# A fused graph-attention block in 33 groups, two of them of half size, instead of 32 equal groups

### What does this kernel compute?

```python
Wh = h @ W
Whc = Wh.reshape(B, C, k, Fd)                    # k = 64
e = leaky(jnp.squeeze(Whc @ a, -1), 0.2)
scores = jax.nn.softmax(blocks * e[..., :, None], axis=-1)
out = jnp.einsum('bcij,bcjf->bcif', scores, Whc)
y = leaky(out @ W1 + b1, 0.01)
y = leaky(y @ W2 + b2, 0.01)
z = y @ W3 + b3 + out
z = layernorm(z) * ln_g + ln_b
x = layernorm(x + z)
```

### What does the change do?

The list of group sizes becomes 2, then 31 times 4, then 2 tiles; offsets into x, adj and out, the counts that semaphores wait for, and the extent of every instruction follow the size. GpSimd normalises all tiles of a group but the last one, so one tile of a small group. Where the first norm of group g and the second norm of group g-1 share an instruction, it is split in two if their sizes differ. The order of the steps in every engine's loop is as it was, and the loop makes one pass more.

```diff
-GROUPS = B * N // ROWS
-GPB = N // ROWS
-BG = ROWS // BLK
+SIZES = [2] + [TG] * 31 + [2]
+GROUPS = len(SIZES)
+FIRST_TILE = [sum(SIZES[:g]) for g in range(GROUPS + 1)]
+BPB = N // BLK
...
+def tiles(g):
+    return SIZES[g]
+
+
+def norms(g):
+
+    if real(g) and real(g - 1) and tiles(g) == tiles(g - 1):
+        return [(slice(0, 2), tiles(g))]
+    return [(slice(k, k + 1), tiles(g - k)) for k in range(2) if real(g - k)]
...
 def wait_half(eng, sem, g, half):
 
-    eng.wait_ge(sem, 2 * g + half + 1)
+    if g >= 0:
+        eng.wait_ge(sem, FIRST_TILE[g] // 2 + half + 1)
+
+
+def wait_halves(eng, sem, g):
+
+    if g >= 0:
+        eng.wait_ge(sem, FIRST_TILE[g + 1] // 2)
...
-                    for s in range(TG - 1):
+                    for s in range(tiles(g) - 1):
                         last = pool.tensor_scalar(o[g % RING][:, s, :], r[g % RING][:, s, :],
...
             def newton_1(g):
                 if real(g) or real(g - 1):
-                    k = norms(g)
                     wait(dve, y0_made, g)
                     wait(dve, var1_copied, min(g, GROUPS - 1))
-                    wait(dve, mv_made, g - 1, 2)
-                    V.scalar_tensor_tensor(pair(half_ps[g % 2])[:, k, :], stat(g, 1)[:, k, :], EPS,
-                                           y0[g % 2][:, k, :], op0=ALU.add, op1=ALU.mult).then_inc(half_made, 1)
+                    wait_halves(dve, mv_made, g - 1)
+                    for k, n in norms(g):
+                        last = V.scalar_tensor_tensor(pair(half_ps[g % 2])[:, k, 0:n], stat(g, 1)[:, k, 0:n], EPS,
+                                                      y0[g % 2][:, k, 0:n], op0=ALU.add, op1=ALU.mult)
+                    last.then_inc(half_made, 1)
...
             def scaled_z(g, half):
-                if real(g):
+                if real(g) and 2 * half < tiles(g):
...
             def layer_1(g):
                 if real(g):
                     wait(pe, sx_made, g)
-                    T.matmul(y1_ps[:, :], WW1[:, :], sx[g % 2][:, :], start=True, stop=True).then_inc(l1_done, 1)
+                    n = tiles(g) * P
+                    T.matmul(y1_ps[:, 0:n], WW1[:, :], sx[g % 2][:, 0:n], start=True, stop=True).then_inc(l1_done, 1)
...
             def z_of_sx(g):
                 if real(g):
-                    wait(pe, r_made, g - 3, 2)
-                    T.matmul(z_ps[g % 3][:, :, :], ones[:, :], each_tile(b3_rows), start=True, stop=False)
-                    for s in range(TG):
+                    wait_halves(pe, r_made, g - 3)
+                    n = tiles(g)
+                    T.matmul(z_ps[g % 3][:, 0:n, :], ones[:, :], each_tile(b3_rows, n), start=True, stop=False)
+                    for s in range(tiles(g)):
                         T.matmul(z_ps[g % 3][:, s, :], sx[g % 2][:, s * P:(s + 1) * P], Wc[:, :], start=False, stop=False)
```

More of the change, by code:

```diff
@@ L167, in load_xe @@
                     for t in range(2):
-                        sync.dma_start(xe[g % RING][BLK * t:BLK * t + BLK, :, :],
+                        sync.dma_start(xe[g % RING][BLK * t:BLK * t + BLK, 0:tiles(g), :],
                                        half_rows_of(g, t)).then_inc(xe_loaded[g % RING], 16)
@@ L174, in load_adj @@
                     for t in range(2):
-                        sync.dma_start(at[g % RING][BLK * t:BLK * t + BLK, :, :],
+                        sync.dma_start(at[g % RING][BLK * t:BLK * t + BLK, 0:tiles(g), :],
                                        blocks_of(g, t)).then_inc(adj_loaded[g % RING], 16)
@@ L181, in load_x @@
                     wait(sync, u_made, g - RING)
-                    sync.dma_start(xt[g % RING][:, :, :], rows_of(x_flat, g)).then_inc(x_loaded[g % RING], 16)
+                    sync.dma_start(xt[g % RING][:, 0:tiles(g), :], rows_of(x_flat, g)).then_inc(x_loaded[g % RING], 16)
             def store(g):
@@ L187, in store @@
                     wait(sync, o_act_made, g)
-                    sync.dma_start(rows_of(out_flat, g), o[g % RING][:, :, :]).then_inc(stored[g % RING], 16)
+                    sync.dma_start(rows_of(out_flat, g), o[g % RING][:, 0:tiles(g), :]).then_inc(stored[g % RING], 16)
             sync.dma_start(W_sb[:, :], W[:, :]).then_inc(wa_loaded, 16)
@@ L196, in _ @@
             for k in range(RING):
-                sync.wait_ge(stored[k], 16 * (GROUPS // RING))
+                sync.wait_ge(stored[k], 16 * len(range(k, GROUPS, RING)))
         @block.gpsimd
@@ L221, in scores @@
                     wait(pool, e_made, g)
-                    pool.tensor_tensor(score[g % 2][:, :, :], at[g % RING][:, :, :],
-                                       wide(e_lk[g % 2]), ALU.mult).then_inc(scaled, 1)
+                    n = tiles(g)
+                    pool.tensor_tensor(score[g % 2][:, 0:n, :], at[g % RING][:, 0:n, :],
+                                       wide(e_lk[g % 2], n), ALU.mult).then_inc(scaled, 1)
             def shifted_scores(g):
@@ L227, in shifted_scores @@
                     wait(pool, max_made, g)
-                    pool.tensor_tensor(score[g % 2][:, :, :], score[g % 2][:, :, :],
-                                       wide(smax[g % 2]), ALU.subtract).then_inc(shifted, 1)
+                    n = tiles(g)
+                    pool.tensor_tensor(score[g % 2][:, 0:n, :], score[g % 2][:, 0:n, :],
+                                       wide(smax[g % 2], n), ALU.subtract).then_inc(shifted, 1)
             def residual(g):
@@ L233, in residual @@
                     wait_dma(pool, x_loaded, g)
-                    pool.tensor_tensor(u[g % 4][:, :, :], xt[g % RING][:, :, :], each_tile(b_bc),
+                    n = tiles(g)
+                    pool.tensor_tensor(u[g % 4][:, 0:n, :], xt[g % RING][:, 0:n, :], each_tile(b_bc, n),
                                        ALU.add).then_inc(u_made, 1)
@@ L302, in e_sums @@
             def e_sums(g, s):
-                if real(g):
+                if real(g) and s < tiles(g):
                     wait_dma(dve, xe_loaded, g, 2)
@@ L307, in e_sums @@
                                                   accum_out=e_x[g % 2][:, s:s + 1])
-                    if s == TG - 1:
+                    if s == tiles(g) - 1:
                         tile.then_inc(e_summed, 1)
@@ L313, in maxima @@
                     wait(dve, scaled, g)
-                    V.tensor_reduce(smax[g % 2][:, :], score[g % 2][:, :, :], op=ALU.max,
+                    n = tiles(g)
+                    V.tensor_reduce(smax[g % 2][:, 0:n], score[g % 2][:, 0:n, :], op=ALU.max,
                                     axis=AX.X).then_inc(max_made, 1)
@@ L319, in exp_sums @@
                     wait(dve, exp_made, g)
-                    V.tensor_reduce(psum_[g % 2][:, :], prob[g % 2][:, :, :], op=ALU.add,
+                    n = tiles(g)
+                    V.tensor_reduce(psum_[g % 2][:, 0:n], prob[g % 2][:, 0:n, :], op=ALU.add,
                                     axis=AX.X).then_inc(sum_made, 1)
@@ L325, in inverses @@
                     wait(dve, sum_made, g)
-                    V.reciprocal(pinv[g % 2][:, :], psum_[g % 2][:, :]).then_inc(inv_made, 1)
+                    V.reciprocal(pinv[g % 2][:, 0:tiles(g)], psum_[g % 2][:, 0:tiles(g)]).then_inc(inv_made, 1)
             def first_variance(g):
@@ L331, in first_variance @@
                     wait(dve, var1_made, g)
[L332 removed]
+                    V.tensor_copy(stat(g, 1)[:, 0, 0:tiles(g)], var1[g % 2][:, 0:tiles(g)]).then_inc(var1_copied, 1)
             def second_variance(g):
                 if real(g):
[L336 to L337 removed]
+                    wait_halves(dve, mv_made, g)
@@ L352, in newton_2 @@
+                    for k, n in norms(g):
+                        last = V.scalar_tensor_tensor(pair(half_ps[g % 2])[:, k, 0:n], stat(g, 1)[:, k, 0:n], EPS,
+                                                      y0[g % 2][:, k, 0:n], op0=ALU.add, op1=ALU.mult)
+                    last.then_inc(half_made, 1)
             def newton_2(g):
                 if real(g) or real(g - 1):
-                    k = norms(g)
                     wait(dve, half_made, g)
-                    V.scalar_tensor_tensor(pair(corr_ps[g % 2])[:, k, :], pair(half_ps[g % 2])[:, k, :], -0.5,
-                                           y0[g % 2][:, k, :], op0=ALU.mult, op1=ALU.mult).then_inc(corr_made, 1)
+                    for k, n in norms(g):
+                        last = V.scalar_tensor_tensor(pair(corr_ps[g % 2])[:, k, 0:n], pair(half_ps[g % 2])[:, k, 0:n], -0.5,
+                                                      y0[g % 2][:, k, 0:n], op0=ALU.mult, op1=ALU.mult)
@@ L359, in newton_3 @@
+                    last.then_inc(corr_made, 1)
             def newton_3(g):
                 if real(g) or real(g - 1):
-                    k = norms(g)
                     wait(dve, corr_made, g)
-                    V.scalar_tensor_tensor(rstd[g % RING][:, k, :], pair(corr_ps[g % 2])[:, k, :], 1.5,
```

(53 more changed lines are left out.)

37 lines of the change are left out of this document (18 added, 19 removed).

### What does the profiler show before the change?

One profiled execution on the slowest core, in us unless ns is written; L12 is line 12 of the kernel. 1 busy time (PEld: TensorE's weight loads), 2 busy tenths in 40 slices (PEclk: granted clock), 3 DMA queues, 4 the chain that ended last, 5 costly groups with the idle time before them and its releaser, 6 DMA issues. The chain is left out here.

```text
span 190.4 us, 4537 instructions
## 1 busy us (share of the span) xinstructions
PE 171.2 (90%) x1013; PEld 127.2 (67%) x1013; DVE 160.4 (84%) x1000; ACT 161.1 (85%) x619; POOL 141.9 (75%) x243
## 2 busy tenths in 40 slices
PE   1778999999999999999999999999999999999400
PEld 1324877777777777777777787777777777777200
DVE  1543369999999999999999999999999999877771
ACT  0363799999999999999999999999999999988621
POOL 4248356588888888998888888888888888984633
PEclk9996999999999999999999999999999999999975
DMA  4699996688788766665766667666533111132113
GB/s 120 127 229 221 203 220 176 182 226 216 199 225 241 218 177 181 183 188 149 203 189 187 194 185 195 185 178 193 153 110 112 55 51 40 39 96 62 55 55 110
DMA packets 70075, 30.12 MB, mean 158 GB/s; under 512 B 20000, under 2 KB 70048, under 8 KB 70048
## 3 DMA queue, kind: packets, MB, share of 16 engines
q1 hardware_dynamic: 68752, 29.44, 58.8%
q10 hardware_dynamic: 1296, 0.40, 1.4%
HBM read 21.43 MB, written 8.39 MB: 157 GB/s over the span
## 5 line engine op out<-in xcount | busy, mean ns | idle before, releaser
L242 POOL TENSOR_SCALAR o<-r,rstd,nmr 128x128 f32<-128x128 f32 x96 | 41.9, 452 | 8.0 <-DVE nmr L369 8.0
L582 PEld LDWEIGHTS sx_ps<-pT,x 128*128 128x128 f32 x256 | 33.6, 192 | 15.9 <-issue 14.9
L234 POOL TENSOR_TENSOR u<-x,b_bc 128x512 f32<-128x512 f32 x32 | 40.8, 1275 | 0.0
L228 POOL TENSOR_TENSOR score<-score,smax 128x256 f32<-128x256 f32 x32 | 19.6, 612 | 25.0 <-DVE smax L314 24.9
L607 PE MATMUL z_ps<-W3c,y 128*128 128x128 f32 x256 | 37.0, 288 | 1.0 <-ACT y L494 1.0
L377 DVE SCALAR_TENSOR_TENSOR z_ps<-z_ps,rstd,g_bc 128x128 f32<-128x128 f32 x128 | 36.2, 351 | 0.2
L502 ACT ACTIVATE sq_junk<-z_ps 128x128 f32<-128x128 f32 x128 | 33.6, 277 | 2.0 <-PE z_ps L607 1.6
L601 PEld LDWEIGHTS z_ps<-Wc,sx 128*128 128x128 f32 x256 | 33.6, 192 | 1.5 <-issue 0.3
L607 PEld LDWEIGHTS z_ps<-W3c,y 128*128 128x128 f32 x256 | 31.0, 191 | 5.4 <-ACT y L494 2.0
L582 PE MATMUL sx_ps<-pT,x 128*128 128x128 f32 x256 | 34.1, 277 | 0.5 <-ACT pT L475 0.5
L305 DVE CUSTOM_DVE_ANT_0 e_junk<-xe,own_ps 128x128 f32<-128x128 f32 x128 | 32.9, 279 | 1.9 <-DMA xe<-in_x 1.9
(11 more groups left out here) (65 smaller groups left out, 252.1 us busy)
## 6 DMA issues: line engine op xcount, KB each, us to landing
xe<-in_x SPq DMA_DIRECT2D x64, 128.0 KB, 3.3
x<-in_x SPq DMA_DIRECT2D x32, 256.0 KB, 3.4
out<-o SPq DMA_DIRECT2D x32, 256.0 KB, 2.3
adj<-in_adj SPq DMA_DIRECT2D x64, 64.0 KB, 2.8
W_sb<-in_L_gnn_W ACTq DMA_DIRECT2D x3, 64.0 KB, 3.0
W_sb<-in_L_gnn_W SPq DMA_DIRECT2D x1, 64.0 KB, 2.5
b_bc<-in_L_gnn_b ACTq DMA_DIRECT2D x1, 64.0 KB, 4.2
b_bc<-in_L_gnn_ln_b ACTq DMA_DIRECT2D x1, 64.0 KB, 4.4
```

The costliest lines, as they stand in the source:

```text
L234: pool.tensor_tensor(u[g % 4][:, :, :], xt[g % RING][:, :, :], each_tile(b_bc), ALU.add).then_inc(u_made, 1)
L242: last = pool.tensor_scalar(o[g % RING][:, s, :], r[g % RING][:, s, :], rstd[(g + 1) % RING][:, 1, s:s + 1], nmr[g % RING][:, s:s + 1], op ...
L582: last = T.matmul(sx_ps[:, s * P:(s + 1) * P], xt[g % RING][:, s, :], pT[g % 2][:, s, :, :].rearrange("p t i -> p (t i)"), start=True, sto ...
```

### How fast was the old version?

| what | value |
| --- | --- |
| time, median of three runs | 191.61 us |
| profiled execution, its own time | 192.18 us |
| its span | 190.4 us |
| TensorE matmul busy | 171.2 us (90%) |
| VectorE busy | 160.4 us (84%) |
| ScalarE busy | 161.1 us (85%) |
| GpSimd busy | 141.9 us (75%) |
| VectorE busy from 51.4 to 100 us | 47.32 of 48.60 us |
| ScalarE busy from 51.4 to 100 us | 47.28 of 48.60 us |
| granted TensorE clock, 16 to 20 us | 0.61 |
| granted TensorE clock, 20 to 175 us | 1.00 |

### What did the forecast say?

With TensorE, VectorE and ScalarE nearly without idle time in the middle, entry and exit were taken to count: 191.6 + 3.0 (exit) - 1.4 (entry) = 193.2 us, leaned to 193.0 us, range 191.0 to 194.6.

### Did it help?

Change in run time: +1.4%.

The changed kernel takes 194.65 us (median of four, 194.22 to 195.21) against 191.76 us for the kernel before, a ratio of 1.014 with a 95% interval of 1.0109 to 1.017: it is slower by about 2.9 us. The profiled executions lie closer together, with spans of 192.2 and 190.4 us.

The account below looks back on a forecast made before the run.

Parts of the forecast that it names:

- the account of the exit: At the kernel's end: added pass 4.3 us, later easing 0.5 us, minus 0.8, 0.9 and 0.1 us: 3.0 us more.
- the entry: At the kernel's start: TensorE needs half the time for group 0's products, 1.7 us, of which 1.4 us counted as saved.
- The lift that I put on the clock: On the whole time: the sum of 193.2 us leaned to 193.0 us, as the clock rise may help a little.
- The rival that I had named for the other side: Middle limited by work, so the small group's last pass hides, costing 2 us, not 4.3: 190.7 us; chance 0.19 faster.

### Why the prediction had the direction and the account of the exit right and the size wrong

I forecast 193.0 us, 1.4 us more than the kernel before, with a range up to 194.6 us. Measured were 194.65 us at first and 195.19 us the second time, 2.9 us and 3.3 us more than the kernel before timed beside them. The direction and the account of the exit held; the entry was mis-sized, and a smaller term outside the span was put at nothing. Stretches below go by VectorE's variance copy, its first step for a group: from one copy to the next is one pass.

**The main cause of the slowdown: one more pass, of nearly full length, that the half-size groups pay back only in part.** Every engine goes through one pass per group, and in a pass its steps serve several neighbouring groups. The work in two small groups is that of one, but the passes are two. In the changed kernel's trace the added pass stands at the exit and is 4.30 us long on VectorE, from the last full group's variance copy at 179.62 us to the small group's at 183.92 us. Against it stand 1.0 us from the entry and 1.8 us behind the last copy, with 0.3 us of longer passes ahead: 1.8 us more in the span. Kernels that leave out the last two tiles agree: with the first group small and no group added the kernel took 0.6 us less than before, with the last one small 2.1 us less. One more full pass of 5.0 us and the 0.3 us outside the span bring that to 2.6 us more, an estimate that comes near the 2.9 us measured.

**Exit: forecast and found.** I had said that a whole pass of 4.3 us for the 31st full group comes in (4.30 us), that the passes ahead lengthen by 0.5 us (0.3 us), and that the small group gives back 0.8 us in VectorE's last pass, 0.9 us in GpSimd's tiles and 0.1 us in the store, 1.8 us together (1.78 us: 0.7, 0.85 and 0.2 us). With only the last group small and nothing appended (126 tiles), the last copy stood at 180.24 us against 180.34 us with a full one: halving the last group shortens nothing ahead of its own copy, as VectorE is still in the pass of the full group ahead.

**Entry: the step that failed.** I gave 1.4 us for it, as half of the products of the first group on TensorE. In the trace the second group's residual product came 1.10 us sooner and the copies in the middle 1.0 us sooner. Between the residual products of the first and the second group the halved products saved 0.93 us (4.11 us instead of 5.04). The last layer, of which I had counted half of 1.1 us, gave back 0.11 us only: behind it TensorE waited 0.24 us for ScalarE's copy of the next group. I had taken the second group's probabilities as fixed at 17.74 us, and they came at 18.18 us: GpSimd waited until 11.75 us for that group's adjacency blocks to land, where before it started on them at 11.17 us. At the median of many executions the gain was smaller still: the kernel with only its first group small took 0.6 us less, with two tiles left out.

**A term that I put at nothing.** In kernels with 33 groups the time of an execution is 2.1 us longer than its span, in those with 32 groups 1.8 us, in every execution whose span is on record. These 0.3 us are part of the slowdown and were not in the sum. What they are stays open.

**The lift that I put on the clock has no support.** I leaned the sum down by 0.2 us because "the clock rise may help a little". From 14 to 20 us the mean granted clock was 0.72 in the profiled executions of both kernels. In one execution of the changed kernel the granted clock came back to 1.00 by 19 us, in another it stayed at 0.50, which is 1.2 GHz, until past 22 us, and the first variance copy came at 24.51 instead of 22.95 us. That execution had a span of 194.0 us, the other one 192.2. The Trainium skill says on its page "TensorE: Matmul & The Clock Gate", in the part on the HAM clock gate, that the clock has two levels chosen by how busy TensorE has been lately, and that the moment of the change varies from run to run; the two traces agree, with 0.50 and 1.00 in the same 3 us of one program. The entry with a full first group varies too: with the clock at 1.00, 0.72 and 0.50 from 14 to 20 us, three kernels that share it had their first copy at 24.07, 24.62 and 25.61 us. So the clock moves either entry, and at the same clock the small first group keeps its lead in that copy, of 1.7 us at 0.72 and 1.1 us at 0.50 (of which the next passes take back 0.67 us). Whether it makes the low clock more frequent or longer was not tested: spans with it spread over 2.2 us in six executions of the changed kernel and 1.9 us in ten of the one with only the first group small, those of the kernel before over 1.0 and 1.5 us in eleven and nineteen.

**What is left open of the size.** The profiled pair differs by 1.8 us in the span, the medians by 2.9 us in the time. Part of the gap is the 0.3 us outside the span: the own times of the two profiled executions, 194.36 and 192.18 us, already differ by 2.2 us. The other 0.7 us lie in the choice of the pair: the profiled execution of the kernel before was 0.4 us above its median, and that of the changed kernel 0.3 us below its own. That the clock at the entry makes these differences fits the two traces of the changed kernel, and was read in no further execution of it.

**The rival that I had named for the other side was wrong.** It was that the middle is limited by work and not by passes, so that an added small group hides beside the full one. With the two small groups side by side in the middle, all tiles done and both ends as before, the kernel took 4.2 us more (196.65 against 192.47 us), nearly a whole pass of 5.03 us. I myself had expected no more than 1.9 us there. The busy times pass by pass show the reason: while the small groups stood in VectorE's early steps TensorE was full (5.04 of 5.04 us), and while they stood in TensorE's products VectorE was full (4.81 of 4.81 us, TensorE 3.80). TensorE lost 2.6 us in idle time that way, and had one pass of 6.15 us to catch up. With four small groups in a row three passes fell to about 4 us and two added passes cost 6.9 us, so a pass in the middle isn't a chain of fixed length either: in these rows its length is within 0.35 us of the busy time of the engine that has the most to do. At the exit that no longer holds: there VectorE was busy for 3.63 of the 4.30 us, and waited 0.56 us of the rest for ScalarE.

**Where the small groups stand decides the rest.** With both at the end instead of one at each end the kernel took 0.3% more than before instead of 1.4%. Its exit cost 1.2 us instead of 2.8: the added pass was 3.59 us instead of 4.30, the end behind the last copy 7.7 us instead of 8.3, and the passes ahead did not lengthen. It gives up the 1.0 us of the small first group for that and still wins.

### What carries over to other kernels?

In a kernel whose engines serve neighbouring groups in one pass, price an added group as a pass, not as its work: here two half-size groups gave back 0.8 of 5.03 us in the middle, and a pass is relieved only when every nearly full engine has a small group in it at the same time. What a small last group saves is the part behind its own first dependent step, and the full group ahead keeps its place. At the entry the halved products were worth less than half their time here (0.93 us saved, with half of them at 1.7 us): look at what each engine waits for next, a load or another engine's copy. And compare two executions at the entry only with TensorE's granted clock beside them: here it moved the first copy of one and the same entry by more than the small group gained.

### What did the runs show of the hardware?

At full rate, with TensorE busy all the time, VectorE and ScalarE 97% and GpSimd 85%, the length of a pass was the same to 0.01 us for some 24 passes (5.02 us). The entry of one and the same program differed by 1.56 us between two executions, with 14 products of TensorE against 21 in the same 3 us at granted clocks of 0.50 and 1.00.

In both executions whose clock fell before 14 us (the repeat of the change, and the kernel with the pair in the middle), twelve dummy products at 7 us had taken only 4.30 and 4.21 us, and TensorE was then idle for 2.94 and 2.42 us; in the kernel before they took 5.33 us with 1.26 us of idle time behind.

In the kernel with four small groups in a row the granted clock also fell in the middle, to 0.71 and 0.87 over two passes, behind a gap of 1.75 us of TensorE. With the pair in the middle TensorE was busy for only 3.98 and 3.80 of 4.81 us and 3.35 of 4.09 us, with no gap above 0.6 us, and the clock stayed at 1.00.
